# Self-attention in a decoder layer: score banks apart from transpose banks, and one value matmul for both query blocks

### Which function is being tuned?

```python
scores = jnp.einsum('bqhd,bkhd->bhqk', Q, K)
scores = jnp.where(causal[None, None], scores, -jnp.inf)
attn = jax.nn.softmax(scores.astype(jnp.float32), axis=-1).astype(X.dtype)
out = jnp.einsum('bhqk,bkhd->bqhd', attn, V).reshape(B, S, D)
return out @ Wo.T + bo
...
x = x + _L0_attn_ref(_layernorm(x, axis=-1), ...)
x = x + _L0_xattn_ref(_layernorm(x, axis=-1), ctx_2048, mask_BxS2_bk0)
x = x + _L0_ffn_ref(_layernorm(x, axis=-1), ...)
```

### What was edited?

Scores now alternate between two pairs of banks (0, 1 and 2, 3), and the transposed probabilities have banks 4 and 5 to themselves, one pair for all. Scores of pair v wait until the row extremes of pair v - 2 are taken; transposes of pair v wait until those of pair v - 1 are copied. TensorE's queue holds, for each group, both pairs' scores, then the values of the group two back, then the transposes of the odd pair before and of the even pair just scored. The queues of VectorE and ScalarE are put in a matching order, and the output projection and the other work of the first batch element take new places in all three queues. The value matmuls of key block 0 cover both query blocks in one instruction of 256 columns, so that there are eight in place of twelve for a group.

```diff
--- before.py
+++ after.py
@@ -191,7 +191,8 @@
         XS_BANK, XT_BANK, XV_BANK = (7, 2, 4, 5), (3, 4, 6, 3), (1, 2, 4, 5)
         NV = 2 * B * NG
         Q_BANK = (2, 7)
-        TAIL = 2 * NG + 3
+        NU = B * NG
+        T_BANK = (4, 5)
 
         block = ctx.enter_context(nc.Block())
 
@@ -398,34 +399,39 @@
                 a.activation(xpt[c % 2].rearrange("p h q -> p (h q)"), PS[:, XT_BANK[c], :], ACT.Copy
                              ).then_inc(xpt_done, 1)
 
-            for v in range(NV + 2):
-                if v == 2:
+            def take_odd(w):
+
+                act.wait_ge(pT_done, 2 * w + 2)
+                if w >= 4:
+                    act.wait_ge(av_done, w // 2 - 1)
+                a.activation(pt[:, w // 2 % 2, 2 * (w % 2) + 1, :, :].rearrange("p c q -> p (c q)"),
+                             PS[:, T_BANK[1], 0:BLK * P], ACT.Copy).then_inc(pt_done[1], 1)
+
+            def take_sums(u):
+
+                b, hg = divmod(u, NG)
+                act.wait_ge(av_done, u + 1)
+                a.activation(osum[:, hg, b * S:(b + 1) * S], PS[:, 6, 0:S], ACT.Copy).then_inc(o_done, 1)
+
+            exps(0)
+            for u in range(1, NU + 1):
+                exps(2 * u - 1)
+                if u == 1:
                     high_queries(1)
-                if v < NV:
-                    exps(v)
-                if v == 3:
+                take_odd(2 * u - 2)
+                if u < NU:
+                    exps(2 * u)
+                if u >= 2:
+                    take_sums(u - 2)
+                take_odd(2 * u - 1)
+                if u == 2:
                     high_gate_up(0, 0, 0)
-                if 1 <= v <= NV:
-
-                    w = v - 1
-                    act.wait_ge(pT_done, 2 * w + 2)
-                    if w >= 4:
-                        act.wait_ge(av_done, w // 2 - 1)
-                    a.activation(pt[:, w // 2 % 2, 2 * (w % 2) + 1, :, :].rearrange("p c q -> p (c q)"),
-                                 PS[:, 2 * (w % 3) + 1, 0:BLK * P], ACT.Copy).then_inc(pt_done[1], 1)
-                if v >= 3 and v % 2 == 1:
-                    u = (v - 3) // 2
-                    b, hg = divmod(u, NG)
-
-                    act.wait_ge(av_done, u + 1)
-                    a.activation(osum[:, hg, b * S:(b + 1) * S], PS[:, 6, 0:S], ACT.Copy).then_inc(o_done, 1)
-                if v == NV:
-                    context_exp(0)
-
-                if v == 4:
+                if u == 3:
                     high_down(0, 0, 0)
-                if v == 5:
+                if u == 4:
                     high_gate_up(1, 1, 0)
+            context_exp(0)
+            take_sums(NU - 1)
             context_take(0)
             context_exp(1)
 
@@ -656,59 +662,64 @@
                 dve.wait_ge(x3_done, c + 1)
                 row_stats(x3, c)
 
-            for v in range(NV + 2):
-                if v == 0:
-                    dve.wait_ge(causal_done, 2)
-                if v < NV:
-                    for j in range(2):
-                        dve.wait_ge(sc_done, 2 * v + j + 1)
-                        if v >= 2:
-                            dve.wait_ge(exp_done, 2 * v + j - 3)
-                        for qc, cols in ((0, slice(0, P)), (1, slice(P, BLK * P))):
-                            i = v_.tensor_tensor_reduce(out=masked[:, v % 2, j, cols], in0=PS[:, 2 * (v % 3) + j, cols],
-                                                        in1=causal[:, cols], scale=1.0, scalar=HUGE, op0=ALU.add, op1=ALU.min,
-                                                        accum_out=nmax[:, v % 2, j, qc:qc + 1])
-                        i.then_inc(max_done, 1)
-
-                if v == NV:
-                    dve.wait_ge(lnT_done, 4)
-                    v_.tensor_copy(xT[:, :, 0:S], PS[:, 7, :].rearrange("p (k n) -> p k n", k=KD)).then_inc(xT_done[0], 1)
-                if v == 1:
-                    take_queries(1)
-                if v == 2:
+            def row_extremes(v):
+
+                for j in range(2):
+                    dve.wait_ge(sc_done, 2 * v + j + 1)
+                    if v >= 2:
+                        dve.wait_ge(exp_done, 2 * v + j - 3)
+                    for qc, cols in ((0, slice(0, P)), (1, slice(P, BLK * P))):
+                        i = v_.tensor_tensor_reduce(out=masked[:, v % 2, j, cols], in0=PS[:, 2 * (v % 2) + j, cols],
+                                                    in1=causal[:, cols], scale=1.0, scalar=HUGE, op0=ALU.add, op1=ALU.min,
+                                                    accum_out=nmax[:, v % 2, j, qc:qc + 1])
+                    i.then_inc(max_done, 1)
+
+            def take_even(w):
+
+                dve.wait_ge(pT_done, 2 * w + 1)
+                if w >= 4:
+                    dve.wait_ge(av_done, w // 2 - 1)
+                v_.tensor_copy(pt[:, w // 2 % 2, 2 * (w % 2), :, :].rearrange("p c q -> p (c q)"),
+                               PS[:, T_BANK[0], 0:BLK * P]).then_inc(pt_done[0], 1)
+
+            dve.wait_ge(causal_done, 2)
+            row_extremes(0)
+            row_extremes(1)
+            take_queries(1)
+            for u in range(1, NU):
+                take_even(2 * u - 2)
+                if u == 1:
                     low_queries(1)
-                if v == 3:
+                row_extremes(2 * u)
+                if u == 6:
+                    outputs(0, 0, 7)
+                take_even(2 * u - 1)
+                if u == 7:
+                    dve.wait_ge(lnT_done, 3)
+                    v_.tensor_copy(attT[:, :, 0:S], PS[:, 7, :].rearrange("p (k n) -> p k n", k=KD)).then_inc(attT_done[0], 1)
+                row_extremes(2 * u + 1)
+                if u == 2:
                     take_values(1)
-                if v == 5:
+                if u == 3:
                     v_.tensor_scalar(pen[:, :], maskf[:, :], -1.0, -NEG, ALU.add, ALU.mult).then_inc(pen_done, 1)
                     v_.tensor_reduce(valid1[:, :], maskf[:, :].rearrange("p (b m) -> p b m", b=B), AX.X, ALU.max).then_inc(pen_done, 1)
-                if v == TAIL + 4:
-                    context_scale(0)
-                if 1 <= v <= NV:
-
-                    w = v - 1
-                    dve.wait_ge(pT_done, 2 * w + 1)
-                    if w >= 4:
-                        dve.wait_ge(av_done, w // 2 - 1)
-                    v_.tensor_copy(pt[:, w // 2 % 2, 2 * (w % 2), :, :].rearrange("p c q -> p (c q)"),
-                                   PS[:, 2 * (w % 3), 0:BLK * P]).then_inc(pt_done[0], 1)
-                if v == TAIL - 3:
+                if u == 5:
                     dve.wait_ge(valid_ps, 1)
                     v_.tensor_copy(valid[:, :], PS[:, 7, 0:B]).then_inc(valid_done, 1)
-                if v in (TAIL - 1, TAIL):
-                    outputs(0, v - TAIL + 1, 7)
-                if v == TAIL + 1:
-                    dve.wait_ge(lnT_done, 3)
-                    v_.tensor_copy(attT[:, :, 0:S], PS[:, 7, :].rearrange("p (k n) -> p k n", k=KD)).then_inc(attT_done[0], 1)
-                if v == TAIL + 2:
-                    dve.wait_ge(xb_done, 1)
-                    dve.wait_ge(proj_done, QC)
-                    residual(0, 0, PS[:, 7, 0:D])
-                if v == TAIL + 3:
-                    residual(0, 1, PS[:, 7, D:2 * D])
-                    centre(0)
-                if v >= NV:
-                    context_max(v - NV)
+                if u == 6:
+                    outputs(0, 1, 7)
+            take_even(NV - 2)
+            dve.wait_ge(xb_done, 1)
+            dve.wait_ge(proj_done, QC)
+            residual(0, 0, PS[:, 7, 0:D])
+            residual(0, 1, PS[:, 7, D:2 * D])
+            centre(0)
+            take_even(NV - 1)
+            dve.wait_ge(lnT_done, 4)
+            v_.tensor_copy(xT[:, :, 0:S], PS[:, 7, :].rearrange("p (k n) -> p k n", k=KD)).then_inc(xT_done[0], 1)
+            context_scale(0)
+            context_max(0)
+            context_max(1)
 
             for qc in range(QC):
                 outputs(1, qc, (5, 0)[qc])
@@ -922,12 +933,9 @@
 
                     pe.wait_ge(kl_done, g + 1)
                     pe.wait_ge(ql_done, g + 1)
-                if v == 2:
-                    pe.wait_ge(k_done, KD)
-                if v >= 3:
-                    for j in range(2):
-                        pe.wait_ge(pt_done[j], v - 2)
-                outs = [PS[:, 2 * (v % 3) + j, :] for j in range(2)]
+                if v >= 2:
+                    pe.wait_ge(max_done, 2 * v - 2)
+                outs = [PS[:, 2 * (v % 2) + j, :] for j in range(2)]
                 tiles = [slice(HP * (2 * pair + j), HP * (2 * pair + j + 1)) for j in range(2)]
                 for out, tile in zip(outs, tiles):
                     t.matmul(out[:, 0:P], qpar[tile, g, r, b * S:b * S + P], kT[tile, g, b * S:b * S + P],
@@ -941,10 +949,14 @@
 
             def turn(v):
 
+                if v == 0:
+                    pe.wait_ge(k_done, KD)
                 for j in range(2):
```

(65 more changed lines are left out.)

### What does the profiler show before the change?

How to read it: one execution, slowest core, us unless ns; L and a number is a source line. 1 busy time by engine, 2 the same in 40 slices (tenths; PEclk the granted TensorE clock), 3 DMA queues, 4 the chain that set the end, 5 groups by cost and what they waited for, 6 DMA issues and landing times.

```text
span 230.9 us, 4563 instructions
## 1 busy us (share of the span) xinstructions
PE 222.6 (96%) x1481; PEld 177.8 (77%) x1481; DVE 179.4 (78%) x431; ACT 130.1 (56%) x258; POOL 75.2 (33%) x65
## 2 busy tenths in 40 slices
PE   7999989998999999989999999999999999999995
PEld 2588767875485788778888888888888888888884
DVE  3779896969267458679889879879879879879775
ACT  2138999766341617384484384385385385375561
POOL 6621460001002010426426426425425435435222
PEclk9999999999999999999999999999999999999999
DMA  5991042000000000022422431331331330410002
GB/s 170 381 387 34 0 140 91 3 4 0 0 3 0 0 0 4 0 62 76 139 60 77 136 71 65 136 79 57 136 88 48 136 102 34 136 45 0 1 3 91
DMA packets 7856, 17.30 MB, mean 75 GB/s; under 512 B 913, under 2 KB 2978, under 8 KB 7714
## 3 DMA queue, kind: packets, MB, share of 16 engines
q1 hardware_dynamic: 7232, 16.52, 21.8%
q10 hardware_dynamic: 610, 0.60, 0.9%
HBM read 16.59 MB, written 0.52 MB: 74 GB/s over the span
## 4 chain that ended last, share of the span: by engine, by line
PE 79%; DVE 9%; ACT 6%; issue 3%; POOL 2%; POOLq 0%; DVEq 0%; ACTq 0%
PE PS L1119 34%; PE PS L1135 20%; PE PS L987 3%; ACT pr L382 3%; PE PS L1001 3%; PE PS L1085 3%; DVE masked L668 2%; PE PS L947 2%; PE PS L961 2%; PE PS L978 2%; PE PS L895 2%; PE PS L883 1%; DVE HL L798 1%; PE PS L1165 1%; DVE qpar L574 1%
## 5 line engine op out<-in xcount | busy, mean ns | idle before, releaser
L296 POOL TENSOR_TENSOR WLg<-raw_g,WHg 128x1024 fp32r<-128x1024 f32 x16 | 38.2, 2390 | 58.4 <-ACT WHg L352 58.4
L793 DVE SCALAR_TENSOR_TENSOR pt<-pt 128x512 f32<-128x512 f32 x30 | 49.4, 1646 | 4.2 <-DVE pt L789 2.2
L478 ACT ACTIVATE HH<-pt 128x512 fp32r<-128x512 f32 x30 | 18.9, 632 | 52.3 <-DVE pt L793 52.1
L1119 PE MATMUL PS<-XH,WHg 128*128 128x512 f32 x120 | 47.0, 392 | 0.0
L1119 PE MATMUL PS<-XL,WHg 128*128 128x512 f32 x120 | 46.9, 390 | 0.0
L1119 PE MATMUL PS<-XH,WLg 128*128 128x512 f32 x120 | 46.7, 389 | 0.0
L1135 PE MATMUL PS<-WHd,HH 128*128 128x256 f32 x120 | 35.3, 294 | 1.0 <-DVE HL L798 0.8
L1135 PE MATMUL PS<-WLd,HH 128*128 128x256 f32 x120 | 33.9, 282 | 0.0
L1135 PE MATMUL PS<-WHd,HL 128*128 128x256 f32 x120 | 33.9, 282 | 0.0
L303 POOL TENSOR_TENSOR WLd<-raw_w,WHd 128x512 fp32r<-128x512 f32 x16 | 20.7, 1296 | 32.9 <-ACT WHd L358 32.9
L798 DVE TENSOR_TENSOR HL<-pt,HH 128x512 fp32r<-128x512 f32 x30 | 22.2, 738 | 11.0 <-ACT HH L478 11.0
(11 more groups left out here) (154 smaller groups left out, 358.5 us busy)
## 6 DMA issues: line engine op xcount, KB each, us to landing
raw_g<-we_d SPq DMA_DIRECT2D x16, 512.0 KB, 4.0
raw_w<-we_d SPq DMA_DIRECT2D x16, 256.0 KB, 2.6
ctxT<-ctxT_d SPq DMA_DIRECT2D x1, 1024.0 KB, 10.1
ctx_sb<-ctx_d SPq DMA_DIRECT2D x1, 1024.0 KB, 12.3
wqkv<-wqkv_d SPq DMA_DIRECT2D x3, 256.0 KB, 6.1
out_d<-x SPq DMA_DIRECT2D x4, 128.0 KB, 1.7
rows<-rows_d ACTq DMA_DIRECT2D x1, 264.0 KB, 5.7
x<-x_d ACTq DMA_DIRECT2D x2, 128.0 KB, 2.8
```

Source lines behind the costliest of these rows:

```text
L296: g.tensor_tensor(WLg[slot][:, :, :, :].rearrange("p k g f -> p (k g f)"), raw_g[slot][:, :], WHg[slot][:, :, :, :].rearrange("p k g f -> ...
L478: a.activation(HH[slot][:, m, :], hid[:, m, :], ACT.Copy).then_inc(hh_done, 1)
L793: v_.scalar_tensor_tensor(out=hid[:, m, :], in0=glu[:, m, :], scalar=GLU_MAX, in1=upc[:, m, :], op0=ALU.min, op1=ALU.mult).then_inc(hid_do ...
L1119: i = t.matmul(PS[:, 2 * m + part, :], w[slot][:, k, part, m * P:(m + 1) * P], xx[:, k, :], start=(n == 0), stop=(n == 3 * KD - 1))
```

### How fast was the old version?

| | |
|---|---|
| time, median of 3 | 232.58 us (232.44 to 232.84) |
| the profiled execution | 232.66 us, span 230.9 us |
| TensorE clock granted | 1.00 in the whole span |
| PE / DVE / ACT / POOL busy | 222.6 / 179.4 / 130.1 / 75.2 us |
| exponentials, L382, ACT x64 | 23.7 us, 443 ns each |
| expert matmuls, L1119 and L1135, share of the chain | 34% and 20% |

### What did the forecast say?

ScalarE was taken to bound the kernel up to mid self-attention, TensorE from about 37 us. +2.35 + 0.9 - 1.8 - 0.4 - 0.4 = +0.65 us, plus 0.55, gave about +1.2 us: 233.8 us, range 231.8 to 235.4.

### What happened to the run time?

The kernel now needs 0.89% more time.

| | before | changed |
|---|---|---|
| time, median of 5 | 232.62 us (232.44 to 233.19) | 234.57 us (234.26 to 235.99) |
| ratio | | 1.0089 (95%: 1.0062 to 1.0116) |
| the profiled execution | 232.66 us, span 230.9 us | 235.99 us, span 234.3 us |
| PE / DVE / ACT busy | 222.6 / 179.4 / 130.1 us | 220.0 / 178.9 / 130.5 us |

The changed kernel is slower by 1.95 us. The granted clock is the share of full speed at which TensorE was let run. The five times of the changed kernel stand in two groups, 234.26, 234.33 and 234.57 us with a mean granted clock of 0.992 to 0.993, and 235.81 and 235.99 us with 0.984 to 0.985; the profiled execution is one of the second.

A forecast was written before the change was run, and what follows sets the result against it.

The forecast's parts named there:

- ScalarE sets the pace up to the middle: Up to the middle of self-attention: ScalarE is the limit, so earlier scores win no more than half a microsecond.
- the faster outcome that the forecast allowed for: Scores in their own banks let ScalarE run without gaps, middle 2 us forward, 231.7 us; chance of faster 0.26.
- The wider value matmul saves 0.1 us for a group: Value matmuls: as many columns with two thirds of the weight loads, some 0.4 us saved where TensorE is the limit.
- The work that now stands ahead of the projection: First batch element's output projection: scores of pairs 14 and 15 and transposes of pair 13 ahead of it, +2.35 us.
- 0.9 us of waiting for the copy of the transposed attention: Ahead of the output projection: VectorE copies the transposed attention only behind pair 13's probabilities, +0.9 us.
- 0.55 us for the single pair of transpose banks: Transposes: TensorE waits for a copy that ScalarE makes only behind a whole pair of exponentials, 0.55 us added.
- The projection is late by about 3 us: Output projection's start: 2.35 us of work ahead and 0.9 us of waiting, against 0.4 us from the value matmuls.
- From the projection's end to the cross-attention scores 5.2 us in place of 7.0: Stretch behind the output projection: loses two pairs' scores and maxima, keeps residual, statistics and centring; -1.8 us.
- The expert stage passes the delay on: Expert stage behind: bound by TensorE, so it passes on the delay of about 1.2 us.

### Why was the prediction right in direction and short in size?

The changed kernel took 234.57 us and the kernel before 232.62. The forecast was 233.8 us, 1.2 us slower, with a range of 231.8 to 235.4 us.

**The main cause.** The output projection of the first batch element begins 3.66 us later (52.48 us in place of 48.82), and the stretch from its end to the first cross-attention scores is only 2.0 us shorter (4.9 us in place of 6.9). The difference, 1.62 us, is what TensorE passes on: the scores begin at 59.31 us and not 57.69. Before, VectorE took up the residual 0.1 us behind the projection, and the scores of pairs 14 and 15, the transposes of pairs 13 and 14 and the values of a group covered its chain (two residual sums, their statistics, the centring, and the copy of the transposed result). Now the residual stands behind pair 14's transposes and the copy of that pair's probabilities, 0.8 us after the projection, and only the transposes of pairs 14 and 15 and one group's values are left to cover the chain, about 2.3 us. TensorE waits 1.04 us for the centred rows and 0.87 us for their copy.

Two runs of the changed kernel show what it takes to get this back. With the projection and what leads to it moved ahead in both queues, the projection began 1.6 us earlier and the cross-attention scores not at all (59.34 us; 234.36 us in all): VectorE had the copy of pair 13, the extremes of pair 15 and the copy of pair 14 to do before the residual. With VectorE's part moved too (the extremes of pair 15 and the residual chain ahead of pair 14's copy, the centred rows transposed and copied ahead of pair 15's probabilities) the scores began at 57.45 us and the kernel took 232.59 us beside 232.73 us for the kernel before. So the late projection and the place of the residual chain in VectorE's queue make the cost together. VectorE's part was not tried without the earlier projection, and its moves were not tried one by one; in the changed kernel's trace only the 0.8 us between projection and residual stand open for it alone, which is an estimate.

**A second cost, not foreseen: the clock.** In the profiled execution TensorE's granted clock is 0.50 from 60 to 63 us, the lower of its two levels (1.2 GHz), behind a stretch in which it waited 1.01, 1.04 and 0.87 us within 8 us. The cross-attention scores took 3.50 us in place of 1.96. With dummy matmuls in the last two waits the clock stayed at 1.00, the scores took 1.96 us, and all four times lay between 234.28 and 234.51 us. So the fall costs 1.5 us where it comes, and the two highest of the five times, 235.8 and 236.0 us, fit it; about 1.7 us are there without it. The Trainium skill, page "TensorE: Matmul & The Clock Gate", Part 1, says that the throttled state is the default and that activity releases it; the filled gaps agree.

**Step by step.**

- ScalarE sets the pace up to the middle, at most half a microsecond to win: held. ScalarE was busy 23.0 of the 25 us from 19 to 44 us in the changed kernel, and 23.1 before. The exponentials of pair 10 begin at 41.05 us in place of 40.94, so nothing was won at all. For the same reason the faster outcome that the forecast allowed for, a middle 2 us shorter because the scores have banks of their own, did not come.
- The wider value matmul saves 0.1 us for a group, 0.4 us in all: missed. A group takes 0.79 us in either form, and alone in the kernel before the new form measured 232.62 us beside 232.70. Eight matmuls stream the same 384 columns for each head as twelve, and the four weight loads less took nothing off the chain.
- The work that now stands ahead of the projection, the scores of two pairs and the transposes of one, costs 2.35 us: mis-sized. Two pairs' scores take 1.01 us together and not 1.54, since matmuls of four heads with 32 rows each stand next to each other. That holds in every group, and so TensorE's busy time from 19 us to the projection did not grow, it fell, from 28.5 to 28.1 us. With another group's values put between the two pairs' scores the kernel took 236.35 us, 1.8 us more. The Trainium skill, page "TensorE: Matmul & The Clock Gate", Part 3, says that matmuls in different row groups of the array run at the same time; the trace agrees, with 1.01 us against 1.54.
- 0.9 us of waiting for the copy of the transposed attention, and 0.55 us for the single pair of transpose banks: the first is about right, 1.01 us; the second is far too small as a wait. From 19 us to the projection TensorE stood idle 5.4 us in place of 1.3; 4.0 us of it are transposes that wait for copies out of their one pair of banks. How much of that is a cost was not isolated, as no run gives the transposes a second pair. Up to 39 us it cost next to nothing, since ScalarE was as far as before within 0.1 us. With ScalarE's copy one place earlier in each group, the projection began 0.46 us earlier, at 52.01 us.
- The projection is late by about 3 us, which is what these steps add up to: measured 3.66 us, but by another way. The forecast had 2 us more of work and 1 us more of waiting; the trace has 0.5 us less of work and 4.1 us more of waiting. That the sum came near is luck.
- From the projection's end to the cross-attention scores 5.2 us in place of 7.0: measured 4.9 us. Its parts were 1.0 us to the residual, 3.0 us of residual, statistics and centring, and 1.2 us for the transposition and its copy; they measured 0.8, 2.4 and 1.6 us. That this stretch hangs on the projection was right for the kernel as it stands. It does not follow that an earlier projection helps: with the projection 1.6 us earlier the stretch grew to about 6.4 us.
- The expert stage passes the delay on: held, 3.27 us at 100 us of the span and 3.4 us at its end.

**Where the gain went.** From 19 us to the cross-attention scores (us, then busy time of PE, PEld, DVE, ACT and POOL), before and changed:

```profile
19.00:57.70 38.70, 36.32 (x439) 27.73 (x437) 32.99 (x154) 32.20 (x88) 6.89 (x4) 1.00 0.12 36
```

```profile
19.00:59.30 40.30, 32.98 (x382) 23.80 (x381) 33.69 (x154) 33.05 (x89) 6.81 (x4) 1.00 0.11 35
```

TensorE does 3.3 us less and stands idle 4.9 us more: the transposes wait 4.0 us for copies out of their one pair of banks, the projection and the tail 2.9 us for VectorE. Even with the tail repaired the kernel only comes back to the time of before. ScalarE and VectorE have as much to do as ever (32.4 and 33.3 us of 38.4 in that run), which may be why; what bounds it then was not tried.

### What carries over to other kernels?

When work is moved ahead of a step in one queue, count what is left behind that step to cover the chain that it starts on another engine, and look at what stands ahead of that chain's head in the other engine's queue. Here moving the step alone won nothing (59.34 us in place of 59.31), and moving both brought 1.86 us back. Matmuls of 32 rows were worth placing next to each other, four heads at a time (1.01 us against 1.54), while merging matmuls that shared weights bought nothing (0.79 us either way). A shorter busy time is no gain where the other engines set the pace; it came back as waits. And look at the granted clock before blaming the instructions that ran slowly: behind waits of about a microsecond the fall of the clock cost another 1.5 us in two of five executions.

### What did the runs show of the hardware?

- Behind waits of about a microsecond, three within 8 us (1.01, 1.04 and 0.87), the granted clock fell to 0.50 from 60 to 63 us; a nearly equal stretch with the last two filled kept 1.00 in the profiled execution. With the projection moved ahead the first of the three was gone, and the same fall came behind 0.83 and 0.87 us (the scores took 3.58 us). It is not the same in every execution: two of five times of the changed kernel lie 1.5 us above the others. The kernel before had a mean clock of 0.985 or less in four of the 30 executions beside these runs.
- A second fall cost little. In the profiled execution of the changed kernel it lies between about 104 and 107 us, in the expert stage, where the down-projection matmuls start 0.21 us apart in place of 0.12; the delay against the kernel before was 3.27 us ahead of it and 3.4 us at the end.
